# Transfers of 125 rows split into 112 and 13 rows in a two-layer graph network kernel

### What does this kernel compute?

```python
def layer0(x, ef, src, dst):           # ef: 20625 x 256
    e = relu(ef @ We1 + be1) @ We2 + be2
    msg = relu(x[src] + e)
    h = segment_sum(msg, dst, 625)
    return relu(((1 + eps) * x + h) @ Wn1 + bn1) @ Wn2 + bn2

def layer1(x, ea, src, dst):           # ea: 20625 x 64
    ei = concatenate([x[src], ea], -1)
    core = relu(ei @ W1 + b1) @ W2 + b2
    gate = sigmoid(ei @ Wg + bg)
    out = segment_sum(gate * core, dst, 625) + x
    return layernorm(out) * gamma + beta

x = layernorm(x + layer0(x, ef, src, dst))
x = layernorm(x + layer1(x, ea, src, dst))
```

### What does the change do?

`ROW_PARTS` is rows 0 to 111 and rows 112 to 124 of a tile. The load of `x`, the store of `xtab` and the stores of the first four tiles of `ptab` are issued as two transfers each, one behind the other, by SyncE. Of the last tile of `ptab` SyncE stores the 112 rows and ScalarE the 13. Of each result tile SyncE stores the 112 rows and GpSimd, behind its last gather, the 13. The waits count the added transfers. Broadcast loads to 125 partitions stay whole.

```diff
--- before.py
+++ after.py
@@ -36,6 +36,7 @@
 NP = NODES // NT
 HEAD_TILES = NT - 1
 HEAD = HEAD_TILES * NP
+ROW_PARTS = (slice(0, NP // 16 * 16), slice(NP // 16 * 16, NP))
 HEAD_BLOCK = 33
 NODE_STEP = HEAD_BLOCK + 2
 FIN_GROUPS = ((0, 3), (3, 5))
@@ -204,7 +205,7 @@
 
         s_we1, s_we2, s_w2, s_wp = two("s_we1_"), sem("s_we2"), sem("s_w2"), sem("s_wp")
         s_b2, s_small, s_x, s_idx, s_src, s_nodew = sem("s_b2"), sem("s_small"), sem("s_x"), sem("s_idx"), sem("s_src"), sem("s_nodew")
-        s_xtab, s_ptab, s_out = sem("s_xtab"), sem("s_ptab"), sem("s_out")
+        s_xtab, s_ptab, s_out, s_out_rest = sem("s_xtab"), sem("s_ptab"), sem("s_out"), sem("s_out_rest")
         pool_const, dve_const = sem("pool_const"), sem("dve_const")
         hi_w, lo_w = sem("hi_w"), sem("lo_w")
         xb2_ready, prep, base_ps, off_ps, flag_ready = sem("xb2_ready"), sem("prep"), sem("base_ps"), sem("off_ps"), sem("flag_ready")
@@ -297,11 +298,13 @@
                 sp.dma_start(we1_raw[:, :, cols], rows(We1, HID)[:, :, cols]).then_inc(s_we1[j], 16)
             load0(1, 0, 1)
             sp.dma_start(we2_raw[:, :, :], rows(We2, D)).then_inc(s_we2, 16)
-            sp.dma_start(xn[:, :, :], x.rearrange("(t p) d -> p t d", p=NP)).then_inc(s_x, 16)
+            for part in ROW_PARTS:
+                sp.dma_start(xn[part, :, :], x.rearrange("(t p) d -> p t d", p=NP)[part, :, :]).then_inc(s_x, 16)
             sp.dma_start(be2b[:, :], be2.partition_broadcast(P)).then_inc(s_x, 16)
 
             sp.wait_ge(xb2_ready, NT)
-            sp.dma_start(xtab.rearrange("(t p) d -> p t d", p=NP), xb2[:, :, :]).then_inc(s_xtab, 16)
+            for part in ROW_PARTS:
+                sp.dma_start(xtab.rearrange("(t p) d -> p t d", p=NP)[part, :, :], xb2[part, :, :]).then_inc(s_xtab, 16)
             load0(2, 1, 0)
             load0(3, 1, 1)
             load_attr(0, 0, 0)
@@ -332,13 +335,16 @@
 
             for t in range(NT):
                 sp.wait_ge(p_done, t + 1)
-                sp.dma_start(ptab[t * NP:(t + 1) * NP, :], pt_head[:, t, :] if t < HEAD_TILES else pt_last).then_inc(s_ptab, 16)
+                p_rows = ptab[t * NP:(t + 1) * NP, :]
+                for part in ROW_PARTS[0:2 if t < HEAD_TILES else 1]:
+                    sp.dma_start(p_rows[part, :], pt_head[part, t, :] if t < HEAD_TILES else pt_last[part, :]).then_inc(s_ptab, 16)
             run_steps(sp, load1, NBLK - 1, first=2)
 
             for g, t in OUT_ORDER:
                 sp.wait_ge(res_done[g], t - FIN_GROUPS[g][0] + 1)
-                sp.dma_start(out[t * NP:(t + 1) * NP, :], yn[:, t, :]).then_inc(s_out, 16)
+                sp.dma_start(out[t * NP:(t + 1) * NP, :][ROW_PARTS[0], :], yn[ROW_PARTS[0], t, :]).then_inc(s_out, 16)
             sp.wait_ge(s_out, 16 * NT)
+            sp.wait_ge(s_out_rest, 16 * NT)
 
 
         @block.gpsimd
@@ -391,7 +397,7 @@
             nc.gpsimd.memset(acc[:, :, :], 0.0).then_inc(acc_zero, 1)
 
             pool.wait_ge(s_src, 16)
-            pool.wait_ge(s_xtab, 16)
+            pool.wait_ge(s_xtab, 32)
             for b in range(NBLK):
                 step0(b, b // 2, b % 2)
 
@@ -402,10 +408,13 @@
             pool.wait_ge(s_nodew, 16 * 10)
             nc.gpsimd.tensor_tensor(xn[:, :, :], x1[:, :, :], beta_b[0:NP, :].rearrange("p (o d) -> p o d", o=1).broadcast_to([NP, NT, D]),
                                     ALU.add).then_inc(x1b_done, 1)
-            pool.wait_ge(s_ptab, 16 * NT)
+            pool.wait_ge(s_ptab, 16 * 2 * NT)
             gather(1, 0, ptab, 2 * D)
             for b in range(1, NBLK):
                 gather(1, b, ptab, 2 * D)
+            for g, t in OUT_ORDER:
+                pool.wait_ge(res_done[g], t - FIN_GROUPS[g][0] + 1)
+                pool.dma_start(out[t * NP:(t + 1) * NP, :][ROW_PARTS[1], :], yn[ROW_PARTS[1], t, :]).then_inc(s_out_rest, 16)
 
 
         @block.scalar
@@ -495,6 +504,8 @@
             root(4, slice(HEAD_TILES, NT))
 
             nc.scalar.activation(table_in[:, :], ln_eps[0:1, :], ACT.Sigmoid)
+            act.wait_ge(p_done, NT)
+            act.dma_start(ptab[HEAD:NODES, :][ROW_PARTS[1], :], pt_last[ROW_PARTS[1], :]).then_inc(s_ptab, 16)
 
             def gates(b, q):
 
@@ -867,7 +878,7 @@
             p_step(nc.vector.tensor_tensor(off[0:TAIL, :], off[0:TAIL, :], clamp[0:TAIL, FULL_TILES:FULL_TILES + 1], ALU.add))
             p_step(nc.vector.tensor_tensor(off[0:1, :], off[0:1, :], low_count[:, :], ALU.add))
 
-            dve.wait_ge(s_x, 32)
+            dve.wait_ge(s_x, 48)
             for t in range(NT):
                 nc.vector.tensor_tensor(xb2[:, t, :], xn[:, t, :], be2b[0:NP, :], ALU.add).then_inc(xb2_ready, 1)
 
```

### What did one profiled run look like?

How to read it: one execution, slowest core, us unless ns; L and a number is a source line. 1 busy time by engine, 2 the same in 40 slices (tenths; PEclk the granted TensorE clock), 3 DMA queues, 4 the chain that set the end, 5 groups by cost and what they waited for, 6 DMA issues and landing times.

```text
span 832.1 us, 19750 instructions
## 1 busy us (share of the span) xinstructions
PE 790.1 (95%) x6908; PEld 721.9 (87%) x6908; DVE 638.2 (77%) x965; ACT 461.0 (55%) x721; POOL 503.7 (61%) x417
## 2 busy tenths in 40 slices
PE   6899999999999999999999999879999999999991
PEld 5789899989998999899988898669999999899990
DVE  5398776777677767776776666349999999999995
ACT  4377665666566566656665553225555555555541
POOL 3577766676667666766674641266777766677710
PEclk9999999999999999999999999999999999999996
DMA  4884433443444344334433222176776676666621
GB/s 155 259 233 144 129 108 111 139 120 102 124 139 117 104 126 139 113 99 135 139 117 94 62 82 75 48 205 201 212 215 201 205 211 203 192 205 214 209 59 33
DMA packets 63705, 120.16 MB, mean 144 GB/s; under 512 B 9979, under 2 KB 31589, under 8 KB 63670
## 3 DMA queue, kind: packets, MB, share of 16 engines
q0 software_dynamic: 20864, 63.89, 27.1%
q1 hardware_dynamic: 42374, 55.82, 21.3%
q10 hardware_dynamic: 432, 0.00, 0.0%
HBM read 106.50 MB, written 13.18 MB: 144 GB/s over the span
## 4 chain that ended last, share of the span: by engine, by line
PE 85%; DMA 5%; DVE 4%; issue 3%; POOL 1%; SPq 0%; ACT 0%; DVEq 0%; ACTq 0%; POOLq 0%
PE bank L598 26%; PE bank L582 13%; PE u_banks L582 12%; PE bank L790 12%; PE bank L566 6%; PE bank L758 4%; PE u_banks L777 3%; PE bank L760 2%; PE bank L762 2%; PE u_banks L778 2%; DMA xg<-ptab,src_all 2%; POOL xg L357 1%; DMA be2b<-in_be 1%; DMA xtab<-yn 1%; DMA xg<-xtab,src_all 1%
## 5 line engine op out<-in xcount | busy, mean ns | idle before, releaser
L357 POOL DMA_INDIRECT xg<-ptab,src_all x162 | 178.7, 1103 | 81.4 <-issue 41.6
L357 POOL DMA_INDIRECT xg<-xtab,src_all x162 | 177.3, 1094 | 55.5 <-issue 39.0
L598 PE MATMUL bank<-we_h,hh 128*128 128x256 f32 x648 | 182.5, 282 | 0.3 <-DVE mf_gate L943 0.3
L598 PE MATMUL bank<-we_h,hl 128*128 128x256 f32 x648 | 181.1, 280 | 0.0
L598 PE MATMUL bank<-we_l,hh 128*128 128x256 f32 x648 | 180.7, 279 | 0.0
L366 POOL TENSOR_TENSOR xl<-raw,xh 128x1024 fp32r<-128x1024 f32 (+1 forms) x40 | 94.6, 2364 | 120.7 <-ACT xh L421 120.7
L934 DVE TENSOR_TENSOR hl<-hf,hh 128x512 fp32r<-128x512 f32 (+1 forms) x164 | 115.4, 708 | 57.6 <-ACT hf L453 57.3
L459 ACT ACTIVATE mf_gate<-mf_gate 128x512 f32<-128x512 f32 x81 | 51.2, 632 | 138.8 <-DVE mf_gate L943 138.5
L598 PEld LDWEIGHTS bank<-we_h,hh 128*128 128x128 f32 x648 | 121.3, 187 | 2.8 <-issue 1.4
L598 PEld LDWEIGHTS bank<-we_l,hh 128*128 128x128 f32 x648 | 121.8, 188 | 2.0 <-issue 0.7
L598 PEld LDWEIGHTS bank<-we_h,hl 128*128 128x128 f32 x648 | 121.6, 188 | 0.0
(11 more groups left out here) (146 smaller groups left out, 2052.9 us busy)
## 6 DMA issues: line engine op xcount, KB each, us to landing
raw<-in_efT SPq DMA_DIRECT2D x40, 512.0 KB, 3.9
eparts<-ex SPq DMA_DIRECT2D x80, 128.0 KB
xh<-eparts SPq DMA_DIRECT2D x40, 256.0 KB
er<-in_eaT SPq DMA_DIRECT2D x80, 64.0 KB
xg<-xtab,src_all POOLq DMA_INDIRECT x162
xg<-ptab,src_all POOLq DMA_INDIRECT x162
wn<-in_Wn SPq DMA_DIRECT2D x2, 512.0 KB
ptab<-mf_gate SPq DMA_DIRECT2D x4, 250.0 KB
```

What stands on the lines that cost most here:

```text
L357: nc.gpsimd.indirect_dma_start(xg[:, q, t, 0:width], None, table, bass.IndirectOffsetOnAxis(ap=src_all[:, b * TPB + t:b * TPB + t + 1].bit ...
L598: mm = nc.tensor.matmul(bank[4 + c][:, (t % 2) * D:(t % 2 + 1) * D], v[:, q, k, t * P:(t + 1) * P], we2[w][:, k, :], start=(n == 0), stop= ...
```

### What were the times without the change?

| | |
|---|---|
| time, median of 3 runs | 832.99 us (832.0 to 834.91) |
| profiled execution: its own time | 833.9 us |
| profiled execution: span | 832.1 us |
| TensorE busy | 790.1 us, 95% of the span |
| VectorE busy | 638.2 us, 77% |
| GpSimd busy | 503.7 us, 61% |
| ScalarE busy | 461.0 us, 55% |
| transfers | 120.16 MB, mean 144 GB/s |
| chain that ended last | TensorE 85%, transfers 5%, VectorE 4% |

### What was expected?

The prediction took TensorE to bound the steady state, but not the start, seam and end; 5.1 + 1.1 + 1.9 = 8.1 us saved gave 824.9 us, range 821.2 to 828.8.

### Faster or slower?

The kernel now needs 0.89% less time.

| | time, median | ratio to before, 95% interval |
|---|---|---|
| before | 832.99 us | 1 |
| the change | 825.95 us (823.18 to 827.99, 5 runs) | 0.9911 [0.9888, 0.9933] |
| the change, timed once more | 823.84 us (821.53 to 824.17, 6 runs; before 832.56 us) | 0.9891 [0.9871, 0.9911] |

The kernel is 7 to 9 us faster.

A forecast was written before the change was run, and what follows sets the result against it.

The forecast's parts named there:

- the three places: Where the changed transfers lie and TensorE is not the bound: the start, the seam between the layers, and the end.
- start: Start of the kernel: TensorE gains 2.3 + 2.8 = 5.1 us, which stays since it is continuous behind it.
- seam: Between the layers: the last table tile takes about 2.8 us on 16 engines, not 3.95; gain 1.1 us.
- end: Result stores: SyncE's 6.1 us wait falls to about 2.5; GpSimd's queue ends later, so 1.9 of 3.6 us kept.
- the flag that x delays: Start: VectorE's 2.3 us wait for the last load behind x goes, so the branch flag comes 2.3 us sooner.
- TensorE's wait on GpSimd: Start: GpSimd reaches its split of the next block sooner, so TensorE's 2.8 us wait for it goes.
- the first gather: Start: table store takes about 4.7 us, not 8.85, so GpSimd's first gather starts about 6.5 us earlier.
- The rival: 13-row parts on one engine, extra issues delay the queue, GpSimd's stores land 2 us late: 835 us; chance of slower 0.03.

### Why was the prediction right, and where its terms were off?

The kernel came out at 825.95 us (823.84 when timed again) for a forecast of 824.9 us. The direction and the size were right, and so were the three places. Of the three terms of the sum two were too small (start and seam) and one too large (end), and that the sum lies this close is in part luck, as these misses partly cancel: the gains read from the profiles come to 8.9 to 9.8 us, the medians to 7.0 and 8.7.

**The cause.** The stores of the result, of 125 rows each, kept the 16 transfer engines 3 tenths busy, near 115 GB/s, which is 5 engines' worth. Cut into 112 and 13 rows they kept them mostly 6 to 9 tenths busy, and the time fell by 7 to 9 us. What shows that it is the number of engines, and not the cut into two or the second issuing engine, is the same kernel with 115 and 10 rows: 832.54 us, 0.9998 of before, with transfers at 3 to 4 tenths again. The Trainium skill, page "DMA: Bandwidth & Descriptors", section "Why a DMA increments its semaphore by 16 and not by 1", states the rule: the number of engines is the largest up to 16 that divides the slowest dimension of both source and destination, hence 5 for 125 and for 115 rows, 16 for 112, 13 for 13, with an exception for some copies that GpSimd issues. The traces agree for 125 and 115 rows: 3 tenths is 5 of 16. How many engines 13 rows took by themselves no run here shows.

**Where it counts.** Most of the gain lies at the start, as was forecast: with the load of x and the store of `xtab` split alone the kernel took 825.17 us (826.22 when timed again).

**The start: forecast 5.1 us, measured 6.3 to 7.2 us** (how much earlier VectorE had the input `hT` ready that it makes as layer 0 ends, in the four profiles with the start split). The forecast had two terms, 2.3 us for the flag that x delays and 2.8 us for TensorE's wait on GpSimd. Both held: in the profile of the change block 1 starts 2.6 us sooner, and TensorE's idle time behind it up to 56 us, 4.2 us before, is 1.4 us, 2.8 less. What the forecast left out is what the idle time ahead of block 1 did to the clock. Behind 3.4 us of idle TensorE the granted clock fell (0.89 over 16 to 32 us, so that part of it ran at 1.2 GHz), and the 24 products of block 1's first stage took 7.1 us; behind 1.1 us it stayed at 2.4 GHz, and they took 5.6. That is another 1.5 us, the step that the forecast put at nothing, and the three make 6.9 of the 7.15 us of this profile. At this place eight profiles say the same: the four with an idle time of 3.1 to 3.6 us have 0.89, the four with 1.1 to 1.5 us have 1.00. But the length of the idle time does not decide it alone: ahead of block 2 the clock stayed behind 2.8 us in the kernel before and fell (0.89 over 32 to 48 us) behind 2.9 us with only seam and end split and behind 1.95 us with 115 and 10 rows. The two chains at the start are separate: with the store of the table alone split the time fell by 3.4 us (829.11 against 832.52), `hT` came 3.7 us sooner, and the clock fell as before.

Two smaller steps missed. The forecast had 2.3 us as all that could be had ahead of the table's rows, since VectorE's work ahead of its wait is unchanged; that wait did go, but the work ended about 0.35 us sooner in that execution, so the rows came 2.6 us sooner. And the first gather was to start 6.5 us sooner; it was 7.7 us, as the store saved 5.1 us and not 4.2.

**The seam: forecast 1.1 us, measured 1.6.** The last table store fell from 3.95 to 2.32 us, all of it on the chain, since GpSimd's gathers wait for nothing else. The forecast had priced it at 2.8 us, which it worked out from no row; by bytes alone, 512 KB in 3.9 us, 250 KB would take 1.9 us. The profile of the change shows 3.3 us here, but 1.7 of these are a fall of the granted clock at 520 to 530 us (0.83) that the profile of before happened to hold; kernels with the store whole and no such fall need 14.4 us from `hT` to the gather, with the fall 16.1; with the store split 12.8, with the fall 14.5.

**The end: forecast 1.9 us, measured 1.0.** The forecast priced SyncE's wait for the result at 2.5 us in place of 6.1 and gave back 1.7 for GpSimd's later issues. SyncE's wait did fall, to 2.9 us, and the data was out by about 817.5 us. What was overlooked is what GpSimd does behind its stores: the drain at the end of its program lasts 5.5 us, until 821.2 us, 2.4 us after SyncE had seen every transfer complete at 818.8. So of 3.2 us won 2.2 were lost again. The forecast had the right engine as the last one, and a wrong reason. In the kernel with 115 and 10 rows the drain again ended about 2.3 us behind SyncE's wait, which made that end 2.5 us longer than before. Whether the 13 rows are better issued by SyncE or ScalarE was not tried, so that the 2.2 us could be had is only argued, and why the drain lasts that long is open.

**The rival** of the forecast, 13 rows on a single engine and a slower queue, 835 us, did not come about: the second issue started 0.35 us behind the first, and the table was there 5.1 us sooner after its rows were ready (4.6 us in place of 9.7).

The Trainium skill, page "DMA: Bandwidth & Descriptors", section "Rules for kernel authors", advises against cutting a transfer of 128 partitions into two halves, since both halves use the same 16 engines. The kernel with 115 and 10 rows agrees that a cut by itself gains nothing (0.9998); with 112 and 13 rows the cut raises the busy share of the engines, and the gain comes with that.

### What carries over to other kernels?

Look at the share of busy transfer engines while one transfer is alone: 3 tenths where 9 are to be had can mean that its row count is at fault, as here, where it was mended by cutting off a part that is a multiple of 16. Do it where a chain waits for the transfer; here that is at the start, the seam and the end, and a wait that ends sooner may also keep TensorE's clock up. If GpSimd is to issue the last transfers of a program, count its drain behind them. Where an idle time of TensorE goes, look also at the granted clock of the products behind it: here that was worth another 1.5 us.

### What did the runs show of the hardware that was not expected?

GpSimd's drain at the end of the program took 5.5 us behind five small stores (9.0 us with 115 and 10 rows; 7.4 to 7.8 us where it stands behind gathers only, and there it ends unnoticed under the last blocks), and ended 2.3 to 2.5 us after the last completion that SyncE waited for, in all four profiles in which GpSimd stores a part of the result.

In the seam, with the same waits of TensorE ahead of it (each at most 0.9 us), the granted clock fell in three of eight profiles, which cost 1.7 us each time. Layer 1 too, which the change leaves alone, took between 282.3 and 285.3 us from the first gather to the last normalisation. So one profile against one other (10.7 us) says less on the size of a gain than the medians of several executions (7 to 9 us).
